# Reading an addend straight from PSUM on VectorE, instead of a ScalarE copy in SBUF, in the feed-forward stage

**Profile.** How to read it: one execution, slowest core, us unless ns; L and a number is a source line. 1 busy time by engine, 2 the same in 40 slices (tenths; PEclk the granted TensorE clock), 3 DMA queues, 4 the chain that set the end, 5 groups by cost and what they waited for, 6 DMA issues and landing times.

```text
span 3302.0 us, 47042 instructions; the slowest of 8 cores (3296.2 to 3302.0 us)
## 1 busy us (share of the span) xinstructions
PE 2121.9 (64%) x12051; PEld 1180.1 (36%) x12051; DVE 1629.3 (49%) x4893; ACT 982.5 (30%) x2402; POOL 21.8 (1%) x33
## 2 busy tenths in 40 slices
PE   0756556646556646556556553338888888788887
PEld 0322322322222322222232221125555555455554
DVE  1144344344334334334334424327777777777777
ACT  0211211211121121121121120125555555555554
POOL 0000000000000000000000000000000000000000
PEclk9967766767767767767667665669998999999998
DMA  9000100100200100200200100591001000110000
GB/s 175 13 13 10 55 13 10 55 13 1 64 14 7 58 13 1 64 13 1 64 1 1 49 16 0 106 175 33 33 33 65 33 33 33 37 62 33 33 33 27
DMA packets 84666, 123.41 MB, mean 37 GB/s; under 512 B 36769, under 2 KB 54706, under 8 KB 83378
## 3 DMA queue, kind: packets, MB, share of 16 engines
q1 hardware_dynamic: 70482, 88.41, 8.4%
q0 software_dynamic: 13920, 31.99, 6.1%
HBM read 110.42 MB, written 41.95 MB: 46 GB/s over the span
## 4 chain that ended last, share of the span: by engine, by line
PE 56%; DVE 21%; issue 12%; ACT 5%; DMA 4%; DVEq 1%; ACTq 0%; SPq 0%; another core or an unknown queue 0%; POOLq 0%
PE ps L268 52%; PE ps L272 4%; DVE AC L720 2%; DMA x1fm<-AC 2%; ACT AC L630 2%; DVEq L107 1%; ACT AC L898 1%; DVE AC L717 1%; DVE AC L627 1%; DVE AC L874 1%; DVE AC L1118 1%; DMA AC<-wo 1%; DVE AC L732 1%; DVE AC L743 1%; ACT AC L730 1%
## 5 line engine op out<-in xcount | busy, mean ns | idle before, releaser
L268 PE MATMUL ps<-AC 128*128 128x512 bf16 (+7 forms) x4496 | 978.2, 332 | 664.1 <-DVE AC L720 150.1
L268 PE MATMUL ps<-AC,AW 128*128 128x256 bf16 (+1 forms) x5120 | 855.3, 317 | 17.2 <-DMA AC<-x1fm 16.3
L268 PEld LDWEIGHTS ps<-AC 128*128 128x128 bf16 (+4 forms) x4496 | 410.0, 110 | 1052.1 <-issue 892.8
L268 PEld LDWEIGHTS ps<-AC,AW 128*128 128x128 bf16 x5120 | 525.3, 103 | 354.5 <-issue 142.4
L272 PE MATMUL ps<-AC 128*128 128x128 bf16 (+1 forms) x1155 | 139.8, 301 | 401.7 <-ACT AC L898 204.8
L268 PE MATMUL ps<-AW,AC 128*128 128x512 bf16 (+1 forms) x1280 | 329.5, 423 | 82.3 <-DVE AC L850 40.3
L1066 ACT ACTIVATE AC<-ps,AC 128x256 bf16<-128x256 f32 x512 | 242.6, 474 | 412.9 <-PE ps L268 289.8
L1078 DVE SCALAR_TENSOR_TENSOR AC<-AC 128x256 bf16<-128x256 bf16 x512 | 248.1, 485 | 74.3 <-ACT AC L1072 5.6
L272 PEld LDWEIGHTS ps<-AC 128*128 128x128 bf16 (+1 forms) x1155 | 110.4, 137 | 434.3 <-issue 432.8
L1069 ACT ACTIVATE AC<-ps,AC 128x256 bf16<-128x256 f32 x512 | 239.5, 468 | 3.9
L268 PEld LDWEIGHTS ps<-AW,AC 128*128 128x128 bf16 x1280 | 137.3, 111 | 265.7 <-issue 193.0
(11 more groups left out here) (114 smaller groups left out, 1104.6 us busy)
## 6 DMA issues: line engine op xcount, KB each, us to landing
AC<-x SPq DMA_DIRECT2D x32, 512.0 KB
x1tm<-AC SPq DMA_DIRECT2D x32, 512.0 KB
AC<-x1tm SPq DMA_DIRECT2D x16, 1024.0 KB
y<-AC SPq DMA_DIRECT2D x32, 512.0 KB
AC<-x POOLq DMA_DIRECT2D x8, 1024.0 KB, 9.4
x1fm<-AC SPq DMA_DIRECT2D x32, 256.0 KB
AW<-w POOLq DMA_DIRECT2D x4, 2048.0 KB, 24.6
AC<-w POOLq DMA_DIRECT2D x4, 2048.0 KB, 54.6
```

The costliest lines, as they stand in the source:

```text
L268: t.matmul(o, l, r, start=a, stop=b), wait=wait)
```

**Timings so far.**

| | before |
|---|---|
| median time | 3303.93 us (3303.22 to 3304.16) |
| profiled execution: time, span | 3303.5 us, 3302.0 us |
| TensorE (PE) busy | 2121.9 us, 64% |
| VectorE (DVE) busy | 1629.3 us, 49% |
| ScalarE (ACT) busy | 982.5 us, 30% |
| window 2500 to 2700 us of the feed-forward stage | PE 172.1, DVE 150.6, ACT 111.5 us busy of 200; granted clock 0.92 |
| chain that ended last | PE 56%, DVE 21%, issue 12%, ACT 5%, DMA 4% |

**Computes.**

```python
# attention layer (gated slot attention), then layer norm; then, on x of [16*2048, 1024]:
def _quantum_transform(hidden, theta, w_real, w_imag):
    imag = w_imag * jnp.sin(theta + hidden * 0.1)
    quantum_phase = jnp.cos(theta) * w_real + jnp.sin(theta) * w_imag
    return hidden + quantum_phase * imag * 0.1
hidden = jnp.einsum('bsd,df->bsf', x, W1) + b1        # d 1024, f 4096
q = _quantum_transform(hidden, quantum_phases, quantum_weights_real, quantum_weights_imag)
act = jax.nn.relu(q)
out = jnp.einsum('bsf,fd->bsd', act, W2) + b2
x = _layernorm(x + out, axis=-1)
```

**Patch.** The ScalarE copy of the hidden values into HPB is gone. The VectorE add reads the hidden values from PSUM. The PSUM bank is free for the next matmuls when that add is done, instead of the copy. The add's bf16 addend from HPB becomes the f32 value in PSUM.

```diff
             tk_cos = OP("scalar", lambda s, ph=ph, fc=fc: s.activation(
                 COSD, ph, AF.Sin, scale=0.1, bias=vf("b1c", 64 + fc, 1)),
                 wait=[prev_m2, tk_b1])
-            tk_hp = OP("scalar", lambda s2, ph=ph: s2.activation(
-                HPB, ph, AF.Copy), wait=[tk_mm, prev_m3])
-            hid_free[hsl] = tk_hp
             tk_m1 = OP("vector", lambda v, fc=fc: v.tensor_scalar_mul(
                 M1B, SIND, vf("d2c", fc, 1)), wait=[tk_sin, te_d2, prev_m2])
...
             prev_m2 = tk_m2
-            tk_m3 = OP("vector", lambda v: v.tensor_add(M3B, M2B, HPB),
-                       wait=[tk_hp, tk_m2, prev_act.get("last")])
+            tk_m3 = OP("vector", lambda v, ph=ph: v.tensor_add(M3B, M2B, ph),
+                       wait=[tk_cos, tk_m2, tk_mm, prev_act.get("last")])
+            hid_free[hsl] = tk_m3
             prev_m3 = tk_m3
             tk_act = OP("vector", lambda v, fc=fc: v.tensor_scalar(
```

**After the run.** New time over old: 1.0153, so slower.

| | before | after |
|---|---|---|
| time | 3303.9 us (3300.3 to 3305.2) | 3343.9 to 3348.2 us |
| ratio after to before | | 1.0153, 95% interval 1.0121 to 1.0184 |
| profiled execution, span | 3302.0 us | 3345.7 us |
| VectorE busy, ScalarE busy | 1629.3, 982.5 us | 1664.0, 868.4 us |
| feed-forward part, first to last sine, all cores | 1079.8 to 1082.2 us | 1115.6 to 1121.1 us |

The changed kernel is slower by about 42 us (3346 less 3304).

What follows compares the result with a forecast made beforehand. The prediction took TensorE's 1.74 us step to bound the last stage's steady part, with ReLU waits at chunk ends on the path. 3303.9 us plus 32 x 0.13 = 4.2 us gave about 3308 us, range 3302 to 3324.

Steps and rivals of the forecast that it cites:

- TensorE paces the steady steps at 1.74 us: Last stage, steady part: groups of four matmuls start 1.74 us apart and TensorE never waits there.
- the ReLU is 0.87 us early: Steady steps of the last stage: the ReLU result a matmul group reads ended 0.87 us before that group.
- the add grows by 0.13 us: VectorE add in each step: 418 ns with a PSUM operand against 292 ns with both operands in SBUF.
- That the ScalarE copy saves nothing: Last stage: removing the 384 ns copy per step saves nothing, as ScalarE idles while waiting for TensorE.
- 1.58 + 0.13 = 1.71 us, still below 1.74: Steady steps: VectorE's ReLU-to-ReLU time grows from 1.58 to 1.71 us, below TensorE's 1.74, so they keep their pace.
- The margin of 0.03 us: Steady steps: VectorE's predicted 1.71 us against TensorE's 1.74 us, called a narrow margin.
- the 4.2 us: First and last step of each of sixteen chunks: 32 waits for the ReLU, each about 0.13 us later.
- The slower way that it named: Last stage: VectorE loop of 1.80 us uses up TensorE's slack after 15 steps, 16 us lost; slower overall given 0.39.

**Why the prediction was wrong.**

The prediction was 3308 us, most likely no measurable difference, with a range to 3324; the measured time is 3343.9 to 3348.2 us, against 3303.9 before.

**Main cause.** In the feed-forward part TensorE needs 1.74 us for a step and VectorE needed 1.58 us when it did not have to wait. The change made VectorE's loop 0.20 us longer, 1.77 to 1.78 us, so VectorE sets the pace and TensorE, with 1.74, waits for it. Two parts make the 0.20 us: the add, with an f32 addend from PSUM in place of a bf16 one from SBUF, takes 422 ns instead of 292 (0.13 us), and the add's wait for the matmul stands behind its wait for the multiply-add, which puts the add's start 0.66 us instead of 0.59 us after the multiply-add's (0.07 us). Neither passes 1.74 us alone. With the wait alone added to the old kernel (loop 1.65) the kernel took 3303.8 us; with the PSUM read but that wait put ahead of the other (loop 1.71) it took 3310.4 to 3312.7 us; with 0.20 us of useless columns in the multiply-add instead of either, loop 1.77 to 1.78 us, it took 3340.8 us.

**What bounds the stage, and the size of the PSUM read.** The prediction said that TensorE paces the steady steps at 1.74 us, that the ReLU is 0.87 us early, and that the add grows by 0.13 us. All three were right: the add took 422 ns, against 418 forecast. The row with the 418 ns (L639) is a multiply of two f32 operands, one of them in PSUM, not an add, so it was a near relative and not the same case. It also doesn't show that PSUM is what costs. The same trace has a multiply of two f32 operands that are both in SBUF:

```profile
L536 DVE TENSOR_TENSOR AC<-AC 128x256 bf16<-128x256 f32 x32 | 13.6, 426 | 3.3
```

At 426 ns it is no faster, so the 0.13 us fits the change from bf16 to f32, whatever memory the value lies in. No run varied the type alone in this add.

**That the ScalarE copy saves nothing.** Right: with the copy still made and only the add reading PSUM the kernel took 3339.8 us, no more than without the copy.

**"1.58 + 0.13 = 1.71 us, still below 1.74".** This step failed: the loop measured 1.77 to 1.78 us. It counted the operation and left out the waits, though the diff adds `tk_mm` to the list behind `tk_m2`. In the old list the wait for the other engine (`tk_hp`, ScalarE's copy) stood ahead of `tk_m2` and was dealt with while VectorE was busy with the multiply-add. In the new one VectorE comes to the wait for TensorE only after the multiply-add's has been met. It had been met long before, and still costs 0.07 us. The profile writes it as idle time ahead of the add, released by TensorE: 81.0 us in all, about 0.17 us each time.

The trace also holds the waits themselves, which the page of the profile leaves out: instructions of 21 ns each in VectorE's queue. Here are the two between a multiply-add's start and its add, in the view of their line, first in the changed kernel (multiply-add 2522.98, add 2523.64), then with the order turned (2503.25 and 2503.84):

```profile
L107 DVEq EVENT_SEMAPHORE  x2: 21/21/21, 2523.5 to 2523.6; - x2
```

```profile
L107 DVEq EVENT_SEMAPHORE  x2: 21/21/21, 2503.3 to 2503.8; - x2
```

On the cores shown, all 512 steps are alike. The wait for the multiply-add is over 0.52 us after that operation's start in both kernels. In the changed kernel the wait for TensorE follows 0.07 us later and the add 0.07 us after that; with the order turned, the wait for TensorE is dealt with 0.04 us after the multiply-add's start, and the add comes 0.07 us after the other wait. The Trainium skill's page "Perfetto Trace Analysis", section "Identifying Dependency Chains", says that instructions which wait on multiple engines may have separate semaphore instructions put ahead of them; the trace agrees, with two of them ahead of every add.

**The margin of 0.03 us.** The prediction called it narrow and still put the likeliest case on its safe side. It also took slack as constant. Two or three steps in a chunk come late in every kernel, most by some 0.3 us in the changed one (2.07 or 2.13 instead of 1.77); the traces name no cause. With a loop of 1.58 us a lateness is regained at 0.16 us a step, with 1.71 at 0.03, and with 1.78 never. The kernel with the wait put first is the case that the prediction describes. Its feed-forward part took 1085.8 us in the mean of the cores, against 1081.4 before, so the 4.2 us that the prediction summed up for the heads and tails of the chunks came out in size. A third of it was luck: by place it is 0.1 us a chunk at the head, 0.1 between chunks, and 0.1 in the steady steps, where the prediction saw none. The whole kernel took about 8 us more (3311.6 against 3304.1 at the middle), a difference that its interval doesn't tell from none.

**The slower way that it named.** A loop of 1.80 us and 3324 us. That VectorE's loop could pass TensorE's pace was the right mechanism, but not for the reasons given: the add took no longer than forecast, and no disturbance by ScalarE's reads showed. And at a loop of 1.78 us the time was already 3346. Its estimate let 0.87 us of slack absorb 15 steps and then counted only the 0.06 us of the others. Measured from the ReLU's end to the start of TensorE's group on it (medians over 15 chunks of the core shown), the slack of the changed kernel is 0.67 us at the fifth step, falls by 0.04 us a step and by about 0.3 us with a late step, and from about the twelfth step on it is 0.15 us, the least that it is anywhere. Before, it is 0.87 us from the fourth step to the thirtieth.

Per chunk the traces show 2.5 us. Added up from ReLU to ReLU and averaged over 15 chunks of the cores shown, the last 27 intervals of a chunk took 46.90 us before and 48.48 after. Of these 1.6 us, 1.0 us is the pace (27 times 1.775 less 1.737 us) and the rest late steps that are no longer regained. The first four intervals took 8.01 and 8.74 us, 0.7 us more, and the stretch from the last ReLU to the next chunk's first 13.53 and 13.75, 0.2 us more.

A part of the 0.7 us at the head fits a side effect on TensorE's clock. TensorE idles for about 8 us between chunks, and its clock then is at 0.50, the 1.2 GHz level. Before, it rose when TensorE had worked again for some 3.6 us (from 2548.44); windows of start and end, busy times, granted clock:

```profile
2550.00:2552.00 2.00, 2.00 (x10) 1.36 (x9) 1.14 (x4) 0.00 (x0) 0.00 (x0) 0.50 1.02 309
2552.00:2554.00 2.00, 2.00 (x15) 1.27 (x13) 1.00 (x3) 1.12 (x4) 0.00 (x0) 0.98 1.02 398
```

After, in some chunks, it rose only some 6 us after the restart (2491.83):

```profile
2494.00:2496.00 2.00, 2.00 (x9) 1.12 (x8) 0.96 (x3) 0.45 (x2) 0.00 (x0) 0.50 0.53 72
2496.00:2498.00 2.00, 2.00 (x9) 1.13 (x8) 1.44 (x4) 0.40 (x2) 0.00 (x0) 0.55 0.72 184
```

Added up over the 15 restarts between chunks, TensorE worked at the low level for 48 to 55 us before, depending on the core, for 58 to 71 us after, and for 45 to 54 us with the wait put first. That is 14 us more after than before in the mean. At half speed it is at most 7 us of work, of the 38 us. This part was read from the traces and not isolated by a run.

**What to carry to other kernels.**

Where two engines run in step, compare the loop of the slower one with the pace of the faster with every wait in it, not with the busy time alone: here 0.13 us of operation and 0.07 us of waiting did little or nothing alone (8 us at most), and together cost 42 us. When a change adds a wait to an operation, put the wait that is met early ahead of the one that comes last; that alone took the changed kernel from 3346 to about 3311 us. Work taken off an engine that idles for another was worth nothing here. The copy had been of use to the engine that has no room: the add with its bf16 result took 292 ns and not 422, and the add's wait for it stood in the right place.

**What the runs showed of the hardware.**

- A wait that is long met costs a VectorE operation 0.07 us when it stands behind the wait that comes last, and nothing that shows when it stands ahead of it: 0.66 against 0.59 us from the multiply-add's start to the add's, with PSUM and with SBUF operands alike. Each wait is an instruction of its own in the queue, and the next one follows some 0.07 us after its start.
- VectorE's price for a column differs much by operation. The multiply by a column of scalars (bf16, SBUF) took 286 ns for 256 columns and 351 for 512, 0.25 ns a column; the multiply-add took 485 for 256 and 685 for 448, 1.04 ns a column. The bf16 add took 292 ns with both operands in SBUF and 422 with one in f32 in PSUM. The Trainium skill's page "VectorE: DVE Perf Modes", section "Mode 2×_1P — pack two bf16 into one 32-bit read", says that the faster rate of a two-tensor operation wants 16-bit types; the 292 and 422 ns agree with an add that loses it through the f32 operand, and a multiply of two f32 operands in SBUF took 426 ns, so none of the difference need come from PSUM, though no run varied the type alone.
- ScalarE's sine and cosine reads of PSUM did not lengthen VectorE's add on another bank: 421 or 422 ns in the changed kernel, with the wait put first and with the copy kept, against 418 ns for an f32 multiply of the same width with one operand in PSUM, elsewhere in the kernel.
